# Decay matrices by a VectorE scan instead of TensorE differences, in a fused decoder layer

### What does this kernel compute?

```python
def step(S, inp):                      # 8 heads, 64 channels each, state 128
    dA_t, xdt_t, B_t, C_t = inp        # dA = exp(dt * A), xdt = x * dt
    S = dA_t[:, :, None, None] * S + xdt_t[..., None] * B_t[:, None, None, :]
    y_t = jnp.einsum('bhpn,bn->bhp', S, C_t)
    return (S, y_t)
...
y = y.transpose(1, 0, 2, 3) + D[None, None, :, None] * xh
y = y.reshape(b, l, D_INNER)
y = y * jax.nn.silu(z)
y = y * lax.rsqrt(jnp.mean(y * y, axis=-1, keepdims=True) + 1e-05) * norm_w
return y @ out_proj_w.T
```

### What was edited?

The exponents are no longer made on TensorE. dt*A (16 rows of 128) is transposed on TensorE, copied by ScalarE, stored to a scratch array in DRAM and read back into all 128 partitions by two DMAs (1 MB for all tokens, 0.5 MB for the later half). VectorE makes running sums over each half-head with `tensor_tensor_scan` in six instructions of 128x512, which a 0/1 array resets; ScalarE takes the exponential in place, and VectorE multiplies by C.B in place (six times 128x512, where it was two times 128x1024). The whole sequence is one block: y comes out transposed, with xdt as the stationary operand, so the chunk-to-chunk products and the transposes of the gated result go; the gate is made transposed too. The skip with D moves from GpSimd to VectorE, the sum of squares from ScalarE's accumulation to GpSimd adds and two one-column matmuls. The small softplus steps come ahead of the convolution taps. Keys and queries use banks C0 to C2 and C3 in another rotation, values and the mixer's output others of A0 to A3, a third of the query scaling moves from VectorE to ScalarE, three small VectorE steps in the feed-forward chain go, and all the engines' lists are rearranged.

```diff
 def m12(b):                                          # TensorE
     pe.wait_ge(*at(softplus, b, 16))
-    pe.wait_ge(*at(taps, b, 12 + 5))
-    pe.matmul(A2[:, 0:HEADS], after[:, :], dta[:, 0, :], start=True, stop=True)
-    pe.matmul(A2[:, HEADS:2 * HEADS], upto[:, :], dta[:, 1, :], start=True, stop=True).then_inc(edge_psum[0], 1)
-
-def differences(b, c, banks, free):
-    pe.wait_ge(*at(steps_ready, b, c + 1))
-    for g in range(2):
-        pe.wait_ge(*free[g])
-        pe.matmul(banks[g][:, :], after[:, :], steps[:, c, 4 * g:4 * g + 4, :].rearrange("p h t -> p (h t)"),
-                  start=True, stop=True).then_inc(diff_psum[0], 1)
+    pe.transpose(A1[0:HEADS * NT, 0:P], dta[:, :, :].rearrange("p h c -> p (h c)"), ident[:, :]).then_inc(dta_psum[0], 1)
...
+def spread(b):                                       # DMA queue
+    sp_.wait_ge(*at(dta_copied, b, 1))
...
+    sp_.dma_start(scratch.rearrange("h c t -> (h c) t"), dta_rows[:, :]).then_inc(dta_stored[0], 16)
+    sp_.wait_ge(*at(dta_stored, b, 16))
+    sp_.wait_ge(*at(segment_sum, b))
+    sp_.dma_start(dta_all[:, :, :], scratch.rearrange("h c t -> h (c t)").partition_broadcast(P)).then_inc(dta_spread[0], 16)
+    sp_.dma_start(dta_late[:, :, :], scratch[:, 1, :].partition_broadcast(P)).then_inc(late_spread[0], 16)
...
+SEGMENTS = [(0, 0, 2), (0, 2, 4), (1, 0, 4), (0, 4, 6), (0, 6, 8), (1, 4, 8)]
...
+def segment_sums(u):                                 # VectorE, six a sequence
+    def step(b):
+        late, h0, h1 = SEGMENTS[u]
+        dve.wait_ge(*at((dta_spread, late_spread)[late], b, 16))
+        dve.wait_ge(*at(norm_psum, b))
+        dve.tensor_tensor_scan(segment((decay_all, decay_late), u).rearrange("p h t -> p (h t)"),
+                               segment((dta_all, dta_late), u).rearrange("p h t -> p (h t)"),
+                               beyond[:, late, :], 0.0, ALU.add, ALU.mult).then_inc(segment_sum[0], 1)
...
+def decayed(u):                                      # VectorE, six a sequence
...
+        dve.tensor_tensor(part, part, mix[:, None, :].to_broadcast([P, h1 - h0, P if late else TOKENS]),
+                           ALU.mult).then_inc(decay_ready[0], 1)
...
-def mix_states(c):                                   # TensorE
...
-        for h in range(HEADS):
-            last = pe.matmul((A2, A3)[c][:, h * HDIM:(h + 1) * HDIM], decay[:, c, h, :],
-                             xdt[:, c, h * HDIM:(h + 1) * HDIM], start=True, stop=True)
-        last.then_inc(y_psum[0], 1)
+def mix_states(g):
...
+        for m in range(2):
+            for i in range(2):
+                h = 4 * g + 2 * m + i
+                pe.matmul((A2, A3)[g][HDIM * i:HDIM * (i + 1), m * TOKENS:(m + 1) * TOKENS],
+                          xdt[:, 0, h * HDIM:(h + 1) * HDIM], decay_all[:, h, :], start=True, stop=False)
+            for i in range(2):
+                h = 4 * g + 2 * m + i
+                last = pe.matmul((A2, A3)[g][HDIM * i:HDIM * (i + 1), m * TOKENS + P:(m + 1) * TOKENS],
+                                 xdt[:, 1, h * HDIM:(h + 1) * HDIM], decay_late[:, h, :], start=False, stop=True)
+        last.then_inc(y_psum[0], 1)
-
-def m19(b):
-    pe.wait_ge(*at(xw_ready, b, 1))
-    pe.wait_ge(*at(xt_ready, b, 1))
-    pe.matmul(A0[:, :], cb_off[:, :], xw[:, :], start=True, stop=True).then_inc(yoff_psum[0], 1)
-
-def turn_gated(t):
...
-        for k in range(NI):
-            last = pe.transpose((A1, A2)[t][:, k * P:(k + 1) * P], yg[:, t, k * P:(k + 1) * P], ident[:, :])
...
-    hi, lo = ((C1, C2), (C3, C0))[t]                 # keys and queries
+    hi, lo = ((C0, C1), (C2, C3))[t]
```

More of the change, by code:

```diff
@@ L129, in decoder_layer @@
         xbcT = convt
-        zgate = sb("zgate", [P, NT, INNER])
+        zgate = sb("zgate", [P, NI, TOKENS])
         sp = sb("sp", [P, 10, NT * HEADS])
         dt = sb("dt", [P, NT, HEADS])
[L133 to L139, removed]
-        xdt = sb("xdt", [P, NT, INNER])
[L141 to L147, removed]
+        dta = sb("dta", [P, HEADS, NT])
+        dta_rows = sb("dta_rows", [HEADS * NT, P])
+        dta_all = sb("dta_all", [P, HEADS, TOKENS])
+        dta_late = sb("dta_late", [P, HEADS, P])
+        decay_all = sb("decay_all", [P, HEADS, TOKENS])
+        decay_late = sb("decay_late", [P, HEADS, P])
+        cb = sb("cb", [P, 3 * P])
+        xdt = sb("xdt", [P, NT, INNER])
+        ysq = decay_all[:, 0:NI, :]
         y_var = sb("y_var", [P, NT])
@@ L496, in _ @@
                                pattern=[[-1, P]], channel_multiplier=1)
-            pool.affine_select(out=upto[:, :], in_=upto[:, :], compare_op=ALU.is_ge, fill=0.0, base=0,
-                               pattern=[[1, P]], channel_multiplier=-1)
-            pool.affine_select(out=after[:, :], in_=after[:, :], compare_op=ALU.is_ge, fill=0.0, base=-1,
-                               pattern=[[-1, P]], channel_multiplier=1).then_inc(s_cst, 1)
+            for t0 in (0, 2 * P):
+                pool.affine_select(out=since[:, t0:t0 + P], in_=since[:, t0:t0 + P], compare_op=ALU.is_ge, fill=0.0, base=0,
+                                   pattern=[[1, P]], channel_multiplier=-1)
+            for i, t0 in [(0, 0), (0, TOKENS)] + [(1, P * j) for j in range(4)]:
+                last = pool.affine_select(out=beyond[:, i, t0:t0 + P], in_=beyond[:, i, t0:t0 + P], compare_op=ALU.is_ge,
+                                          fill=0.0, base=-1, pattern=[[1, P]], channel_multiplier=-1)
+            last.then_inc(s_cst, 1)
             pool.wait_ge(s_par, 32)
@@ L596, in turn_wide @@
             def turn_wide(src, done):
-                for g, bank in enumerate((C1, C2, C3)):
+                for g, bank in enumerate((C0, C1, C2)):
                     for i in range(2):
@@ L617, in w3 @@
                 pe.wait_ge(*at(kn_ready, 0, NT))
-                pe.matmul(C0[:, 0:3], ones[:, :], wabs[:, :], start=True, stop=True).then_inc(s_wtot, 1)
+                pe.matmul(C3[:, 0:3], ones[:, :], wabs[:, :], start=True, stop=True).then_inc(s_wtot, 1)
             def m3(b):
@@ L636, in step @@
                     for k in range(ND):
-                        last = pe.matmul(bank[:, 0:TOKENS], w_in[:, k, INNER + m * P:INNER + (m + 1) * P], xnT[:, k, :],
+                        last = pe.matmul(bank[:, 0:TOKENS], w_in[:, k, INNER + BLOCKS[m] * P:INNER + (BLOCKS[m] + 1) * P], xnT[:, k, :],
                                          start=(k == 0), stop=(k == ND - 1))
@@ L651, in m5, with gates @@
                 last.then_inc(dt_psum[0], 1)
-            def gates(t):
+            def gates(g):
                 def step(b):
-                    pe.wait_ge(*at(taps, b, 6 + 5 + t))
-                    for k in range(ND):
-                        last = pe.matmul((A0, A1)[t][:, :], xnT[:, k, t * P:(t + 1) * P], w_in[:, k, 0:INNER],
-                                         start=(k == 0), stop=(k == ND - 1))
+                    pe.wait_ge(*at(taps, b, 6 + 5 + g))
+                    for i in range(2):
+                        m = 2 * g + i
+                        for k in range(ND):
+                            last = pe.matmul((A0, A1)[g][:, i * TOKENS:(i + 1) * TOKENS], w_in[:, k, m * P:(m + 1) * P], xnT[:, k, :],
+                                             start=(k == 0), stop=(k == ND - 1))
                     last.then_inc(z_psum[0], 1)
@@ L698, in turn_inputs @@
                 return step
-            def mix_states(c):
+            def mix_states(g):
                 def step(b):
-                    pe.wait_ge(*at(decay_exp, b, 3 + c))
-                    pe.wait_ge(*at(decay_ready, b, c + 1))
-                    pe.wait_ge(*at(xdt_ready, b, c + 1))
-                    for h in range(HEADS):
-                        last = pe.matmul((A2, A3)[c][:, h * HDIM:(h + 1) * HDIM], decay[:, c, h, :],
-                                         xdt[:, c, h * HDIM:(h + 1) * HDIM], start=True, stop=True)
+                    pe.wait_ge(*(at(taps, b, 12 + 5), at(cb_ready, b, 1))[g])
+                    pe.wait_ge(*at(xdt_ready, b, NT))
+                    pe.wait_ge(*at(decay_ready, b, 3 * (g + 1)))
+                    for m in range(2):
[3 more added lines that the diff above has]
+                                      xdt[:, 0, h * HDIM:(h + 1) * HDIM], decay_all[:, h, :], start=True, stop=False)
+                        for i in range(2):
+                            h = 4 * g + 2 * m + i
+                            last = pe.matmul((A2, A3)[g][HDIM * i:HDIM * (i + 1), m * TOKENS + P:(m + 1) * TOKENS],
+                                             xdt[:, 1, h * HDIM:(h + 1) * HDIM], decay_late[:, h, :], start=False, stop=True)
@@ L708, in step, with m22 @@
                     last.then_inc(y_psum[0], 1)
                 return step
-            def m19(b):
-                pe.wait_ge(*at(xw_ready, b, 1))
-                pe.wait_ge(*at(xt_ready, b, 1))
-                pe.matmul(A0[:, :], cb_off[:, :], xw[:, :], start=True, stop=True).then_inc(yoff_psum[0], 1)
```

(77 more changed lines are left out.)

370 lines of the change are left out of this document (160 added, 210 removed), and 70 rows, old and new, of tables (FIRST, LAST, ORDER).

### What did one profiled run look like?

How to read it: one execution, slowest core, us unless ns; L and a number is a source line. 1 busy time by engine, 2 the same in 40 slices (tenths; PEclk the granted TensorE clock), 3 DMA queues, 4 the chain that set the end, 5 groups by cost and what they waited for, 6 DMA issues and landing times.

```text
span 693.0 us, 10301 instructions
## 1 busy us (share of the span) xinstructions
PE 628.7 (91%) x3466; PEld 424.4 (61%) x3466; DVE 503.2 (73%) x1325; ACT 406.4 (59%) x1003; POOL 140.0 (20%) x142
## 2 busy tenths in 40 slices
PE   4996899989999999989999999989999999987854
PEld 3574567656775767656675666756675667654532
DVE  3977676779758877679858797588767897556545
ACT  1836585368827686277836587277844687148703
POOL 1431051212310052101501023200613022210000
PEclk9999999999999999999999999999999999999986
DMA  8600000001000000000000000000000000000000
GB/s 315 226 1 0 1 12 20 1 1 31 6 12 0 16 17 16 0 1 17 16 16 0 17 16 17 1 0 17 16 17 0 16 1 1 1 0 1 1 15 16
DMA packets 10851, 15.25 MB, mean 22 GB/s; under 512 B 688, under 2 KB 9264, under 8 KB 10800
## 3 DMA queue, kind: packets, MB, share of 16 engines
q1 hardware_dynamic: 10800, 14.61, 6.2%
HBM read 12.51 MB, written 2.10 MB: 21 GB/s over the span
## 4 chain that ended last, share of the span: by engine, by line
PE 66%; DVE 19%; issue 9%; ACT 4%; POOL 2%; DMA 1%; SPq 0%; DVEq 0%; POOLq 0%; ACTq 0%
PE bank L800 7%; PE bank L610 6%; PE bank L831 6%; PE bank L815 6%; PE bank L856 5%; PE bank L637 5%; PE bank L657 4%; PE bank L733 4%; PE bank L674 4%; PE bank L706 4%; DVE hmax L1503 2%; PE bank L602 2%; PE bank L907 2%; DVE conv L1259 2%; DVE hid L1496 2%
## 5 line engine op out<-in xcount | busy, mean ns | idle before, releaser
L1080 ACT ACTIVATE pbuf<-bank,negmax 128x256 f32<-128x256 f32 x192 | 89.3, 478 | 14.9 <-DVE negmax L1423 14.1
L1423 DVE TENSOR_REDUCE negmax<-bank 128x4 f32<-128x1024 f32 x48 | 58.7, 1223 | 32.7 <-PE bank L800 31.9
L1090 ACT ACTIVATE pbuf<-bank 128x512 f32<-128x512 f32 x96 | 58.1, 605 | 26.1 <-PE bank L815 25.7
L1021 ACT ACTIVATE kn<-bank,k_shift,k_rstd 128x512 f32<-128x512 f32 x16 | 12.5, 778 | 94.4 <-DVE k_shift L1201 94.4
L1259 DVE SCALAR_TENSOR_TENSOR conv<-bank,cols,conv 128x255 f32<-128x255 f32 (+1 forms) x144 | 64.1, 468 | 3.0 <-ACT conv L951 2.6
L815 PEld LDWEIGHTS bank<-ident,pbuf 128*128 128x128 f32 x384 | 42.4, 142 | 34.0 <-issue 23.3
L815 PE MATMUL bank<-ident,pbuf 128*128 128x128 f32 x384 | 60.7, 281 | 2.6 <-ACT pbuf L1090 2.1
L800 PE MATMUL bank<-kT,qT 64*128 64x256 f32 x384 | 55.4, 407 | 3.5 <-ACT pbuf L1080 1.5
L525 POOL TENSOR_TENSOR steps<-upto,dta 128x1024 f32<-128x1024 f32 x16 | 30.7, 1932 | 134.3 <-DVE dta L1247 134.3
L637 PE MATMUL bank<-xnT,w_in 128*128 128x256 f32 x192 | 51.0, 411 | 1.1 <-DVE conv L1259 0.2
L831 PE MATMUL bank<-pbuf,vals 128*64 128x256 f32 x384 | 48.9, 388 | 0.6 <-ACT oT L1098 0.4
(11 more groups left out here) (208 smaller groups left out, 1328.8 us busy)
## 6 DMA issues: line engine op xcount, KB each, us to landing
x_sb<-in_x SPq DMA_DIRECT2D x8, 256.0 KB, 2.7
c_sb<-in_ctx SPq DMA_DIRECT2D x8, 256.0 KB, 2.7
out<-y_out SPq DMA_DIRECT2D x8, 256.0 KB, 2.2
w_in<-in_in_proj_t SPq DMA_DIRECT2D x1, 1288.0 KB, 6.6
pbuf<-in_w_gate_t SPq DMA_DIRECT2D x1, 1024.0 KB, 13.4
hbuf<-in_w_up_t SPq DMA_DIRECT2D x1, 1024.0 KB, 13.6
hid<-in_w_down_t SPq DMA_DIRECT2D x1, 1024.0 KB, 14.4
w_k<-in_wk SPq DMA_DIRECT2D x1, 768.0 KB, 8.3
```

Of the source, the lines that this page charges most:

```text
L1080: last = act.activation(prob[:, n % 2, t, :], (C0, C1)[n % 2][:, t * TOKENS:(t + 1) * TOKENS], ACT.Exp, bias=negmax[:, n, t:t + 1], accum_ ...
L1090: act.activation(probT[:, n % 4, :, :], C2[:, :].rearrange("p (j t) -> p j t", j=NT), ACT.Copy).then_inc(probT_ready[0], 1)
L1423: dve.tensor_reduce(negmax[:, 2 * p:2 * p + 2, :], C01[:, :, :].rearrange("p h (t j) -> p h t j", t=NT), op=ALU.max, axis=AX.X, negate=Tru ...
```

### What were the times without the change?

| | us |
|---|---|
| measured, median of 3 | 695.03 |
| the profiled execution, its own time | 695.04 |
| its span in the profile | 693.0 |
| PE busy (TensorE matmuls) | 628.7 (91%) |
| DVE busy (VectorE) | 503.2 (73%) |
| ACT busy (ScalarE) | 406.4 (59%) |
| POOL busy (GpSimd) | 140.0 (20%) |
| PE, the two edge products L666 and L667, all 8 sequences | 2.4 and 2.9 |
| PE, gate projection L657, 64 instructions 512 wide, busy | 28.8 |
| PE, projection L637, 192 instructions 256 wide, busy | 51.0 |
| DVE, C.B copies L1299 and L1301, mean of one | 0.423 and 0.279 |
| DMA of w_in, 1288 KB, issue to landing | 6.6 |

### What was predicted before the run?

TensorE was taken to bound the steady turns, until VectorE is next. 695 - 47 (TensorE) + 8 (VectorE waits) + 3 (start) = 659 us, or 656 with old waits removed by new lists and banks; range 643 to 672.

### Did it help?

New time over old: 1.002, so close to no change.

The changed kernel takes 695.99 us (median of 20 runs, 694.34 to 698.72), the kernel before 694.66 us (20 runs, 694.1 to 696.2). The ratio is 1.002 with a 95% interval of 1.0011 to 1.0029: slower by 0.2%, where 656 us had been forecast.

A forecast was written before the change was run, and what follows sets the result against it.

The forecast's parts named there:

- TensorE time taken away would come off the end nearly one for one: Steady turns: TensorE, busy 75.38 of 78.0 us, bounds the kernel, so its savings shorten the run until VectorE is next.
- 5 to 12 us given back in waits on VectorE: Whole run: VectorE comes close to TensorE's time a sequence, so new waits return 5 to 12 us; 8 in the sum.
- 3 at the start: Start of the run: the trip through DRAM is not hidden there and costs some 3 us.
- TensorE 73 us a sequence against 66 to 70 on VectorE: Busy time a sequence after the change: TensorE falls to 73 us, VectorE rises from 62.9 to 66-70.
- The 3 us that the forecast gave the new lists: Whole run: rearranged lists and banks take some old waits away, bringing 659 us to 656.
- The forecast for TensorE was 47 us less: TensorE's busy time over the run: 85 us removed less 38 added, from 628.7 to about 582 us.
- The new products with xdt: Added on TensorE: 128 instructions 256 wide and 128 of half that width, about 28 us.
- The gate in narrower pieces: Added on TensorE: the gate in 128 narrower instructions, some 5 us more.
- the 85 us counted as taken away: TensorE: differences 30.6 us, old xdt products 30.3, chunk-to-chunk product 8.9, transposes of the gated result 10.0, edge products 5.3.
- the forecast of 0.69 to 1.4: VectorE scans, without a row: each between 0.69 us and twice that, six costing 4.1 to 8.3 us a sequence.
- the trip through DRAM hides in the steady turns: Trip of dt*A: mostly hidden behind about 14 us of VectorE's taps and maxima, except at the start.
- The losing case that the forecast named: Scans cost three times a plain instruction and wait for DMA; VectorE sets 84 us turns, 710 us total; slower: chance 0.05.

### Why was the prediction wrong?

**The main cause.** The forecast was that TensorE time taken away would come off the end nearly one for one, with 5 to 12 us given back in waits on VectorE and 3 at the start. TensorE's busy time fell by 33.4 us and all of it was given back: 16.8 us in the five steady turns, 11.2 before the first sequence leaves attention (its x2), 6.8 after the sixth has left it. In the steady turns the reason is shown. Nearly all the work removed lay in one stage of the turn, the heads (from the first maximum of the scores to the reciprocal of the row sums), where TensorE was busy 34.57 of 34.82 us. Its work there fell by 7.05 us, but the stage only by 4.91 us, to 29.91, and VectorE fills it with 29.73 us. Taking another 1.79 us from TensorE in that stage left it at 29.92 us. In the changed kernel TensorE's time no longer sets the heads.

**Where the error was made.** The step that failed is the size of what is given back. The prediction compared averages: TensorE 73 us a sequence against 66 to 70 on VectorE, hence a few microseconds of new waits. The averages were good (in the same terms, busy time over 8 sequences, 74.4 and 67.9 us were measured); but they are averages over stages with different limits. Before the change VectorE has 24.67 of 30.88 us in the stage of keys and queries, 31.30 of 34.82 in the heads and 6.41 of 13.25 in that of the output projection. Its room in the heads was 3.5 us (up to 6.0 in another turn), and there all six scans and all six products were put. The stage could shrink further than that only because other VectorE work left it. How little VectorE had to give is also seen in the old kernel with less TensorE work: 5.6 us more on VectorE in the heads made the turn 3.3 us longer and the kernel 719.54 us instead of 689.67.

**The other limits.** VectorE alone does not hold the heads either, and easing one engine gave little anywhere. In the new kernel, products in place of scans took 2.75 us from VectorE in the heads, but 0.44 us from the stage and 0.2 us from a turn (692.19 us); leaving out the sums of the exponentials besides, 2.0 us of ScalarE, took another 0.7 us from a turn (687.84 us). In the old kernel, the exponent products in bfloat16 and one product a chunk in place of eight took 3.2 us from TensorE in the heads and 0.9 us from a turn (689.67 us). TensorE, VectorE and ScalarE, at 27.5, 29.7 and 26.2 of 29.9 us, pass the work to each other through fixed lists, and several chains of nearly the same length lie beneath each other. Which one stands third in the old kernel stays open: with less on both TensorE and VectorE it still needed 33.8 us for the heads, and its chain of waits ran through ScalarE's exponentials and TensorE, without VectorE. No run of the new kernel eased TensorE and VectorE together, and none changed the order of the lists or the rotation of the banks by itself. The 3 us that the forecast gave the new lists had no row behind them, and no run shows them.

**What was moved and not removed.** TensorE has 0.78 us more in the stage of keys and queries and 1.47 us more in that of the output projection; these stages grew by 0.62 and 2.75 us. Together with the gain of 4.91 us that leaves 1.5 us a turn of TensorE's 4.8. For the last stage, the timeline shows the transpose of the reciprocals behind the late products with xdt, and 0.78 us of waiting for the product that spreads them over the rows, with nothing beside it. That VectorE's statistics in front of this product were to blame is refuted: put later, they changed nothing (15.99 against 16.00 us). The reading that replaces it comes from the timeline and was not tried by itself.

**Start and end.** Five steady turns gave 8.6 us, 1.4 of them because one turn before had run 3.4 us at half clock. The start took 6.5 us back, where 3 had been forecast, and the last two sequences 3.6 us, where nothing had. What the start lost is only in part explained. From 20 to 60 us TensorE waits 9.2 us for VectorE, before 3.3, and the granted clock from 40 to 60 us is 0.68, before 0.91. With products in place of the scans the first x2 came 1.1 us earlier. A first sequence without the trip through DRAM was no earlier at its first x2, with its own start 1.9 us later, so that trip seems to explain no more than about 2 us. At the end the granted clock, 1.00 before, is 0.61 from 628 to 636 us; two runs of the new kernel without that dip (products for scans, and less TensorE work) took 64.6 us between the last two x2 additions instead of 66.6, against 62.9 before. The rest of both ends was not isolated.

**Sizes.** The forecast for TensorE was 47 us less; it was 33.4. The prices of the new work were not at fault. The new products with xdt kept TensorE busy for 26.3 us, where 28 were reckoned, and 5.0 of these fall in the first sequence, from 40 to 60 us at a granted clock of 0.68; a steady turn has 3.04 us. The gate in narrower pieces cost 28.9 us, as much as before and not 5 more. What was too large is the 85 us counted as taken away. It is a sum of the busy times of groups, and neighbouring groups overlap: those of all groups before add up to 696 us, though TensorE is busy 628.7. In the trace before, the groups that went are alone on TensorE (no other group is busy) for 67.5 us; in the trace after, the new products with xdt, the transpose of dt*A and the one-column sums are so for 25.8. That makes about 42 us less. The other 8 us are groups that became longer, the output projection of the mixer from 30.9 to 33.3 us and the transposes of the probabilities from 60.7 to 62.8 among them. A scan took 1.217 us, inside the forecast of 0.69 to 1.4. That the trip through DRAM hides in the steady turns was right: VectorE waited 0.4 us for it in all. The losing case that the forecast named, a turn of 84 us in place of about 81 and 710 us in all, does not fit the rows: the turn before took 79.0 us.

The Trainium skill, page "Trainium Kernel Development and Optimization", Performance Expectations, calls matmul busy time a bad metric for how close a kernel is to its roofline, since matmuls are pipelined. How far this kernel is from its roofline no run here shows; that busy times of matmuls mislead, the trace shows twice: those of the groups add up to 696 us where TensorE is busy 628.7, and a stage with TensorE busy 99% shrank by 0.3 us (34.82 to 34.55) when 3.2 us of matmuls were taken out.

### What carries over to other kernels?

Cut one turn of a software pipeline into its stages before you value a change, and ask in the stage where work goes and comes who is second there and by how much; a comparison of whole turns hides that. Work that leaves the full engine for the second is paid back when the second has little room in that stage, and here easing one engine by 1.8 to 3.2 us never gave more than 0.7 us of it, so ask for the next limit too. Do not add up busy times of groups that overlap: 85 us by rows were 67.5 us of TensorE. Count start and end by themselves, as half of what was given back here lay there.

### What was not expected of the hardware?

VectorE's steps that combine tanh and convolution (two inputs in SBUF) were faster after the change though nothing in them was changed: 0.419 us on average instead of 0.593. The distribution of their lines, before and then after (min/median/max in ns):

```profile
L1270 DVE SCALAR_TENSOR_TENSOR convt<-convt,conv x48: 409/417/2118, 22.2 to 571.1; 128x256 f32<-128x256 f32 x48
```

```profile
L1255 DVE SCALAR_TENSOR_TENSOR convt<-convt,conv x48: 401/419/427, 24.1 to 576.3; 128x256 f32<-128x256 f32 x48
```

The timelines of VectorE and GpSimd before, in one turn, show four of them taking 3.70 us, where four undisturbed ones take about 1.4, while GpSimd spreads dt*A and adds the output bias:

```profile
329.25 3.70 DVE L1270 SCALAR_TENSOR_TENSOR convt<-convt,conv 128x256 f32<-128x256 f32 x4
```

```profile
328.70 1.90 POOL L525 TENSOR_TENSOR steps<-upto,dta 128x1024 f32<-128x1024 f32 x1
330.55 1.45 POOL L560 TENSOR_TENSOR xres<-x,rows 128x512 f32<-128x512 f32 x1
```

The longest took 1.2 us (in this turn) and 1.7 us (in the run) more than the median, which is nearly the same in both kernels. All ten of the 48 that took over 0.5 us ran beside one of GpSimd's instructions. GpSimd is busy 11.97 us in the heads before and 0.00 after, so part of what the scans cost was paid by this: 7.9 us over the run (27.2 to 19.3). The Trainium skill, page "SBUF — State Buffer", Who interferes with whom, says that a VectorE instruction with two SBUF inputs contends with a GpSimd instruction that reads SBUF, and calls the port pair that they share an exclusive lock. The 2.118 us against a median of 0.417 agree: GpSimd's spreading of dt*A ran beside it from 171.4 to 173.5 us, and the slow step from 171.7 to 173.8. No run took GpSimd's work away by itself. A scan of 512 float32 elements took 1.217 us, 1.8 times a plain product of the same shape (0.682).
